# Rows of maxima placed by ScalarE's DMA queue, the first maxima in a new order, and an early load of the exponential's table

## What was changed

Every `take_max` on ACT now waits for its own copy and issues the two placing transfers itself; SP issues none. In PE's order decode(2), v_product(2) and decode(3) stand earlier and the turn of the first maxima comes after the ninth unit of scores instead of the tenth; DVE splits the first maxima after the sixth reduction instead of the eighth; ACT's order follows. A tiny exponential on ACT after the first demodulation makes the table load happen there.

```diff
@@ SP
-            def place_max(b, half):
-                s = b % SLOTS
-                sp.wait_ge(m_sb, 2 * b + half + 1)
-                for part in range(2):
-                    sp.dma_start(QS[s][MROW + part:MROW + part + 1, 8 * half:8 * half + 8, :],
-                                 NM[8 * part:8 * part + 8, half, :]).then_inc(m_rows[s][half], 16)
...
             for s in range(-3, B + 1):
-                if 0 <= s < B:
-                    place_max(s, 1)
                 if 0 <= s + 2 < B:
                     stack_rows(s + 2)
-                if 0 < s + 1 < B:
-                    place_max(s + 1, 0)
                 if 0 <= s + 3 < B:
                     store_parts(s + 3)
@@ PE
             decode(1)
+            decode(2)
+            v_product(2)
             scores_for_max(0, 0)
-            v_product(2)
             scores_for_max(0, 1)
             scores_for_max(0, 2)
+            decode(3)
             scores_for_max(0, 3)
             scores_for_max(0, 4)
-            decode(2)
             scores_for_max(0, 5)
             scores_for_max(0, 6)
             scores_for_max(0, 7)
             scores_for_max(0, 8)
+            turn_max(0, 0)
             scores_for_max(0, 9)
-            decode(3)
-            turn_max(0, 0)
             scores_for_max(0, 10)
             scores_for_max(0, 11)
@@ ACT, in take_max(b, half), behind the copy to NM
-            def place_first_max(half):
-                act.wait_ge(m_sb, half + 1)
+                act.wait_ge(m_sb, 2 * b + half + 1)
+                s = b % SLOTS
                 for part in range(2):
-                    act.dma_start(QS[0][MROW + part:MROW + part + 1, 8 * half:8 * half + 8, :],
-                                  NM[8 * part:8 * part + 8, half, :]).then_inc(m_rows[0][half], 16)
+                    act.dma_start(QS[s][MROW + part:MROW + part + 1, 8 * half:8 * half + 8, :],
+                                  NM[8 * part:8 * part + 8, half, :]).then_inc(m_rows[s][half], 16)
...
+            def exp_table():
+                nc.scalar.activation(ROOT[:, 1:2], ROOT[:, 0:1], ACT.Exp)
...
             demodulate(0)
+            exp_table()
             modulate(1)
...
             take_qk(2)
+            take_decoded(2)
             take_v(2)
-            take_decoded(2)
+            take_decoded(3)
             take_max(0, 0)
-            place_first_max(0)
-            take_decoded(3)
             part1(2)
@@ DVE
             reduce_max(0, 5)
+            split_max(0, 0)
             reduce_max(0, 6)
             reduce_max(0, 7)
-            split_max(0, 0)
             reduce_max(0, 8)
```

## The program it belongs to

```python
ws = weight[None] * styles[:, None, :]
dcoefs = rsqrt(sum(ws * ws, axis=2) + 1e-8)
y = clip(einsum('blc,oc->blo', x * styles[:, None], weight) * dcoefs[:, None] + bias, -256, 256)
q, k, v = (split_heads(y @ W.T + b) for each of q, k, v)
q, k = rope(q), rope(k)
att = softmax(where(tril, q @ k.T / sqrt(8), -inf))
x = x + (att @ v).reshape(b, t, 128) @ Wo.T + bo
U = (cond_512 @ W_dec + b_dec).reshape(B, 129, 30)      # the "decode"
param = einsum('bik,kj->bij', U, V)
o2 = einsum('bsd,bde->bse', x, param[:, :-1]) + param[:, -1:]
x = x + gelu(o2 @ sign_weights1.T + b1) @ sign_weights2.T + b2
```

## The kernel as it stood

| | us |
|---|---|
| median of three runs | 166.89 (165.05 to 168.81) |
| the profiled execution, its own time | 164.64 |
| its span in the profile | 162.8 |
| PE busy | 144.0 (88%) |
| DVE busy | 111.9 (69%) |
| ACT busy | 102.4 (63%) |
| POOL busy | 54.8 (34%) |

### Profiler output for the unedited kernel

How to read it: one execution, slowest core, us unless ns; L and a number is a source line. 1 busy time by engine, 2 the same in 40 slices (tenths; PEclk the granted TensorE clock), 3 DMA queues, 4 the chain that set the end, 5 groups by cost and what they waited for, 6 DMA issues and landing times.

```text
span 162.8 us, 4170 instructions
## 1 busy us (share of the span) xinstructions
PE 144.0 (88%) x1590; PEld 103.6 (64%) x1590; DVE 111.9 (69%) x222; ACT 102.4 (63%) x213; POOL 54.8 (34%) x56
## 2 busy tenths in 40 slices
PE   1587849669989999999999799999999999999991
PEld 1353424357859869958958678869779765554470
DVE  0779997955938957966975884996945942747262
ACT  3344542088849859868876887897837872952600
POOL 8000049052971972873674579200000000000000
PEclk9999996978999999999999999999999999999999
DMA  3893395813832865673754274460000000001102
GB/s 79 214 389 96 119 166 146 158 37 106 183 83 87 180 191 108 143 214 105 154 86 134 69 162 120 119 103 3 4 6 2 2 4 0 0 0 64 64 35 94
DMA packets 14614, 16.40 MB, mean 101 GB/s; under 512 B 2137, under 2 KB 11977, under 8 KB 14583
## 3 DMA queue, kind: packets, MB, share of 16 engines
q1 hardware_dynamic: 14230, 14.95, 36.7%
q10 hardware_dynamic: 365, 1.20, 2.7%
HBM read 10.64 MB, written 5.37 MB: 98 GB/s over the span
## 4 chain that ended last, share of the span: by engine, by line
PE 38%; POOL 23%; issue 12%; DMA 8%; DVE 6%; SPq 5%; ACT 4%; ACTq 1%; POOLq 0%; DVEq 0%
PE PSM L585 6%; POOL RS L886 6%; PE PST L567 5%; DMA KS<-parts 5%; POOL REST L900 4%; POOL PARTS L906 4%; PE POUT L443 3%; POOL RC L879 3%; POOL RP L894 3%; PE PIN L554 3%; ACT PARTS L696 2%; PE PSM L390 2%; POOL PARTS L903 2%; PE PSM L577 2%; PE PSM L388 2%
## 5 line engine op out<-in xcount | busy, mean ns | idle before, releaser
L987 DVE TENSOR_REDUCE MX<-PSM 128x2 f32<-128x512 f32 (+1 forms) x96 | 61.7, 684 | 19.6 <-PE PSM L390 18.3
L711 ACT ACTIVATE PX<-PST 128x512 f32<-128x512 f32 x96 | 51.7, 597 | 7.7 <-PE PST L421 7.3
L390 PE MATMUL PSM<-KS,QS 128*128 128x128 bf16 x256 | 34.7, 225 | 2.7 <-DMA KS<-parts 2.5
L390 PEld LDWEIGHTS PSM<-KS,QS 128*128 128x128 bf16 x256 | 21.4, 101 | 5.8 <-DMA KS<-parts 4.0
L420 PE MATMUL PST<-QS,KS 128*128 128x128 bf16 x128 | 21.7, 224 | 1.8 <-DMA QS<-NM 1.8
L388 PE MATMUL PSM<-KS,QS 65*128 65x128 bf16 x128 | 22.2, 227 | 0.6 <-DVE MX L987 0.5
L421 PE MATMUL PST<-QS,KS 65*128 65x128 bf16 x128 | 21.7, 224 | 0.0
L443 PE MATMUL POUT<-PX,VA 128*32 128x256 f32 x256 | 20.1, 386 | 0.9 <-ACT PX L711 0.7
L879 POOL TENSOR_TENSOR RC<-QK,ROPE 128x512 f32<-128x512 f32 x6 | 8.5, 1424 | 35.6 <-ACT QK L689 35.6
L886 POOL TENSOR_TENSOR RS<-QK,ROPE 64x512 f32<-64x512 f32 x12 | 15.4, 1280 | 0.9
L388 PEld LDWEIGHTS PSM<-KS,QS 65*128 65x128 bf16 x128 | 12.6, 101 | 4.1 <-DVE MX L987 2.3
(11 more groups left out here) (109 smaller groups left out, 239.7 us busy)
## 6 DMA issues: line engine op xcount, KB each, us to landing
parts<-PARTS SPq DMA_DIRECT2D x32, 128.0 KB, 1.9
KS<-parts SPq DMA_DIRECT2D x16, 128.0 KB, 3.9
QS<-parts SPq DMA_DIRECT2D x16, 128.0 KB, 4.0
QS<-parts SPq DMA_DIRECT2D x16, 64.0 KB, 3.5
KS<-parts SPq DMA_DIRECT2D x16, 64.0 KB, 4.1
PX<-wdec SPq DMA_DIRECT2D x1, 967.5 KB, 7.6
X<-xT SPq DMA_DIRECT2D x1, 768.0 KB, 8.9
outT<-PX SPq DMA_DIRECT2D x3, 256.0 KB, 2.4
```

The costliest lines, as they stand in the source:

```text
L390: m = mm(out[:, at:at + P], QS[s][:, h, q], KS[s][:, h, q], start=True, stop=True)
L711: nc.scalar.activation(PX[:, 6 * (b % 2) + u // 2, 512 * (u % 2):512 * (u % 2) + 512], PST[(12 * b + u) % 3][:, :], ACT.Exp, scale=float(D ...
L987: v.tensor_reduce(MX[:, b % 2, t, h0:h0 + nh], PSM[(12 * b + n) % 3][:, :].rearrange("p (h k) -> p h k", h=nh), AX.X, ALU.max) \
```

## Timing with the edit

New time over old: 1.072, so slower.

The changed kernel takes 177.12 us (median of 4 runs, 176.20 to 177.47) against 166.56 us for the kernel before (4 runs); the ratio is 1.072 (95% interval 1.066 to 1.078), some 12 us slower. Ratios here leave out executions that were disturbed, while medians hold all, so that a ratio need not be that of two medians; the profiled execution of the first experiment was a disturbed one, and its trace isn't read.

A forecast was written before the change was run, and what follows sets the result against it. The prediction took TensorE to bound the kernel from 48 us on. From 166.9 us it took off 2.5 for the start and 1.2 for SyncE, and added 7.7 for ACT's issues: 170.9 us, range 165 to 175.

The forecast's parts named there:

- 0.75 us behind a first half: After the first half's maxima, ACT's issues delay the last exponential, awaited by the value products: 0.75 us in seven batches.
- 1.1 us behind a second: After the second half's maxima, issues delay output copy, demodulation and clip before the Q and K products: 1.1 us, five batches.
- 1.4 less the 0.59 us: Issues hold ACT some 1.4 us twice a batch; after first halves it waits 0.59 us for rotated rows anyway.
- What SyncE gives back: SyncE no longer issues the maxima behind stores and loads: 1.2 us at most come back.
- The discount: On ACT's total loss: 7.7 us taken instead of 10.7, as some will be absorbed.
- a sum of 10.7 us: ACT's issuing losses behind both halves together, 1.1 us in five batches and 0.75 us in seven, before absorption.
- A gain of 2.5 us: At the start, first maxima turned about 1.7 us sooner and the 1.28 us table load in ACT's idle time: 2.5 us together.

The follow-up runs named there:

- the first experiment: Changed kernel with SyncE placing the rows of maxima again (all but batch 0's first half), new start and early table load kept: 166.92 us, ratio 0.992.

## Afterwards

### Why the prediction was right in its direction and wrong in its size

The main cause, shown: in the main loop ACT issues two transfers behind each copy of the maxima, 1.29 us in which it computes nothing, and TensorE, which sets the pace, waits for the results that ACT hands over later. Moving only the placing to ACT cost 7.8% (13 us); giving it back to SyncE with all else changed left the kernel 0.8% faster than before; one transfer per half in place of two brought 177.1 down to 168.2 us, and placing only the first halves from ACT took 172.6 us.

Right:

- That TensorE bounds the loop and that the issues would delay it by ACT's late results, at the three places named: the value products, the copied outputs, and the clip ahead of the Q and K products. TensorE's waits there are 5.9, 4.2 and 2.6 us in the changed kernel, against 0.7, none and 1.1 us (in one repeated step 0.90, 0.51 and 0.38 us, before none of them).
- The size of one step. Forecast were 0.75 us behind a first half and 1.1 us behind a second; the step grew by 0.82 and 1.25 us (12.74 to 14.81 us). By its own figures the first would have been 0.81 us, 1.4 less the 0.59 us that ACT waits there anyway.
- What SyncE gives back by no longer placing rows behind the decoder's transfers: 1.2 us at most were forecast, about 0.9 us came (that step's excess over its neighbour, 13.65 against 12.74 us, is gone).

Wrong, term by term. The copies of the first halves' maxima cut the two profiled executions into stretches; the forecast's terms are put where they belong (the 0.75 us at the first halves of batches 1 to 7, the 1.1 us at the second halves of batches 0 to 4):

| stretch (length before and after, us) | forecast, us | measured, us |
|---|---|---|
| start to the second batch's copy (44.03, 44.92) | -2.5 + 1.1 = -1.4 | +0.9 |
| the next four steps, with projections (52.50, 59.30) | 4 x 1.85 - 1.2 = +6.2 | +6.8 |
| the two steps without projections (21.38, 25.24) | 2 x 0.75 = +1.5 | +3.9 |
| from the last batch's copy to the end (44.89, 46.24) | +0.75 | +1.35 |
| taken off as absorbed | -3.0 | nothing |
| together | +4.0 | +12.9 |

- The discount, 3.0 us: "I take 7.7, as some will be absorbed", from a sum of 10.7 us. At a step with projections nothing more was absorbed than the terms already allowed for: the 0.75 us was net of ACT's idle time, the 1.1 us stood below the 1.4 us that two issues take, and the repeated step grew by more than both together (2.07 against 1.85 us). A repeated step shows why nothing catches up later: ACT's idle 1.29 us ahead of the second half's copy is a wait for TensorE's turn of those maxima, and it is still there, 1.29 us, in the changed kernel.
- The places left out, 3.0 us: the second half was charged "in five batches". In the two steps without new projections the wait for the copied outputs remains, 1.00 and 1.11 us, and those steps grew by 2.19 and 1.67 us, where 0.75 us each were forecast. From the last batch's copy to the end 1.35 us came for 0.75: TensorE waits there 0.82 us for exponentials behind the first half's issues and 0.34 us behind the second's.
- The start, 2.3 us. A gain of 2.5 us was forecast; with the placing given back to SyncE the new order and the early table load together gained 1.35 us (0.45 to 2.3) by the ratio. In the changed kernel the first maxima are copied 1.0 us sooner, but the first scores stand on TensorE behind the second half's maxima, and those come no sooner: their split on DVE into two bfloat16 parts takes 1.04 us instead of 0.17, while an instruction of POOL runs. The freed place of the table load (1.28 us) is filled by the second half's issues (1.29 us). And TensorE's clock, for which the sum had no term, stood at 1.2 GHz for 10.2 us between 22 and 50 us, against 6.8 us before; as an estimate from these figures, 3.4 us more at half of full speed cost up to 1.7 us. How the miss divides between these was not tested.

The medians lie 10.6 us apart and by the ratio 12.0, less than the 12.9 us of the profiled executions, as the one of the kernel before (164.64 us) was quicker than its median (166.56 us).

The Trainium skill, in "DMA: Bandwidth & Descriptors", section "Issuing engines are not separate DMA queues", says that starting transfers from several engines "will only save the time on the sequencer it takes to initiate the DMA, which is usually small relative to the DMA itself". The trace agrees that this time is what changes hands, but here it isn't small: 0.63 us an issue, beside 1.76 us from the end of an issue to the landing of its row where the chain of waits of the kernel before held one (at 90.72 us), and it moved from an engine that computes nothing to one whose results TensorE waits for.

### What to carry to other kernels

Issuing a transfer is work on the issuing engine that busy times don't show; before moving issues to a computing engine, look at what stands next in its order and who waits for that. When a delay has been reckoned net of the idle time at its place and the loop repeats, multiply it by every batch that has the place, the last ones too, and don't discount it again. If a computing engine has to issue, fewer and wider transfers are cheaper: one for both rows held ACT for 0.62 us in place of 1.29, and 1.5% of loss was left in place of 7.2%. In these runs TensorE's clock at the start differed from kernel to kernel: look at it by short windows before a gain there is counted.

### What the runs showed of the hardware

For these two shapes an issue's time went by instruction, not by rows: a transfer of 8 rows of 512 bytes took a median of 627 ns on ACT, one of 16 rows 622 ns. The tile view of the changed kernel and then that of the kernel with one transfer per half (minimum, median, maximum in ns; first and last start in us):

```profile
L730 ACTq DMA_DIRECT2D QS<-NM x32: 627/627/1227, 30.2 to 136.4; - x32
```

```profile
L729 ACTq DMA_DIRECT2D QS<-NM x16: 620/622/1250, 30.8 to 127.0; - x16
```

The split of the maxima on DVE, 128x16 elements, took 0.16 us in the kernel before while POOL was idle, and 1.15 us in the changed one, where it started 0.15 us behind a POOL instruction and ended 0.04 us after it (29.26 and 29.22 us). The second split did the same: 1.04 us, to 34.12 us, behind a POOL instruction that ended at 34.09 us. The Trainium skill, in "SBUF — State Buffer", section "Who interferes with whom", says that a DVE instruction in a two-port mode and a POOL instruction share a pair of ports, and that whoever issues first blocks the other for its whole length; both instances agree, though the traces don't show the mode in which the split ran. All splits of the two kernels bear it out: the 21 that overlapped a POOL instruction ended 0.02 to 0.04 us after it, whatever their length (0.18 to 1.15 us), and the 11 that overlapped none took 0.16 or 0.17 us. No run tried the new start with POOL's instruction moved away, so that this is what held the start back is read from the trace, not tested.
